# TensorE makes no unit products between the beginning and the end of the search

### What is the reference?

```python
h = _layernorm(x) * (1 + ca) + sa
scores = einsum('bhqd,bhkd->bhqk', q, k) / sqrt(8)      # 16 heads of 8, causal
vals, idx = top_k(scores, 32)                           # per head and query
attn = softmax(scores where in the top 32, else -inf)
x = x + ga * (attn @ v @ Wo.T + bo)
h = _layernorm(x) * (1 + cb) + sb
h1 = silu((h @ w1 + b1) * (h @ w3 + b3))                # 8 experts + 1 shared, hidden 176 each
x = x + gb * (sum over chosen experts of w * (h1 @ w2 + b2) + shared)
```

### What does the change do?

48 unit products placed at 16 places in steps 5 to 15, and the 15 ahead of the score tiles 13 to 27, are left out. The 8 and 2 at the beginning stay. The order of everything else is as it was.

```diff
-KEEP_BUSY = {('c', 0): 8, ('h', 0): 2, ('scores', 13): 1, ('scores', 14): 1, ('scores', 15): 1, ('scores', 16): 1, ('scores', 17): 1, ('scores', 18): 1, ('scores', 19): 1, ('scores', 20): 1, ('scores', 21): 1, ('scores', 22): 1, ('scores', 23): 1, ('scores', 24): 1, ('scores', 25): 1, ('scores', 26): 1, ('scores', 27): 1}
+KEEP_BUSY = {('c', 0): 8, ('h', 0): 2}
 PLACED = {
     "PE": {
-        (3, 1): "bias", (5, 8): "busy4 project0", (5, 20): "busy2 norm0", (7, 5): "rows0", (7, 9): "up", (7, 15): "up", (8, 0): "up",
-        (8, 5): "up up", (8, 15): "down", (8, 19): "down down up up down", (9, 5): "busy3 project1", (9, 11): "norm1",
+        (3, 1): "bias", (5, 8): "project0", (5, 20): "norm0", (7, 5): "rows0", (7, 9): "up", (7, 15): "up", (8, 0): "up",
+        (8, 5): "up up", (8, 15): "down", (8, 19): "down down up up down", (9, 5): "project1", (9, 11): "norm1",
         (10, 0): "down down down up", (10, 5): "up up", (10, 6): "rows1", (10, 19): "down up up down down",
-        (11, 5): "up up down", (11, 19): "down down up up busy3", (12, 5): "down up up down busy2", (12, 19): "down down up down up up busy3",
-        (13, 2): "busy3 project2", (13, 5): "down", (13, 7): "norm2", (13, 19): "down down", (14, 2): "up rows2",
-        (14, 5): "up gather12 up up", (14, 6): "down", (14, 15): "down up up up down up up down up busy4 down",
-        (15, 5): "gather13 down up down down up down up", (15, 15): "down up down up down up up down up down down busy7",
+        (11, 5): "up up down", (11, 19): "down down up up", (12, 5): "down up up down", (12, 19): "down down up down up up",
+        (13, 2): "project2", (13, 5): "down", (13, 7): "norm2", (13, 19): "down down", (14, 2): "up rows2",
+        (14, 5): "up gather12 up up", (14, 6): "down", (14, 15): "down up up up down up up down up down",
+        (15, 5): "gather13 down up down down up down up", (15, 15): "down up down up down up up down up down down",
         (15, 20): "gather14",   
-        (15, 6): "busy2",
-        (13, 0): "busy3",
-        (12, 0): "busy3",
-        (11, 0): "busy3",
-        (9, 0): "busy2",
-        (7, 0): "busy2",
-        (5, 4): "busy2",
         (16, 2): "down",
     },
```

### Where does the old version spend its time?

One profiled execution on the slowest core, in us unless ns is written; L12 is line 12 of the kernel. 1 busy time (PEld: TensorE's weight loads), 2 busy tenths in 40 slices (PEclk: granted clock), 3 DMA queues, 4 the chain that ended last, 5 costly groups with the idle time before them and its releaser, 6 DMA issues.

```text
span 218.0 us, 5268 instructions; the slowest of 8 cores (216.6 to 218.0 us)
## 1 busy us (share of the span) xinstructions
PE 198.2 (91%) x1535; PEld 168.4 (77%) x1535; DVE 200.4 (92%) x781; ACT 150.3 (69%) x455; POOL 142.4 (65%) x328
## 2 busy tenths in 40 slices
PE   7887999898989999899999999989999889889895
PEld 7775877686778887778878778867889779678795
DVE  4799999999999999999999999999999999994362
ACT  2549888546879686778786667477587877864550
POOL 3596989999886783688944743557839737682200
PEclk9999999999999999999999999999999999999988
DMA  4895000000000000000000000000000000000000
GB/s 118 167 284 180 2 3 3 0 0 6 0 0 3 0 2 5 2 0 3 0 0 5 12 2 3 0 0 2 3 2 3 14 0 3 0 0 5 12 0 17
DMA packets 3703, 4.67 MB, mean 21 GB/s; under 512 B 675, under 2 KB 3263, under 8 KB 3674
## 3 DMA queue, kind: packets, MB, share of 16 engines
q1 hardware_dynamic: 3242, 4.07, 7.0%
q10 hardware_dynamic: 432, 0.26, 0.4%
HBM read 4.06 MB, written 0.26 MB: 20 GB/s over the span
## 4 chain that ended last, share of the span: by engine, by line
DVE 40%; PE 14%; ACT 3%; issue 2%; POOL 0%; ACTq 0%
DVE WORK L810 21%; DVE TOPV L801 18%; PE pS L1289 2%; PE pY L1632 2%; ACT LEFT L1056 1%; PE pO L1353 1%; PE F L1610 1%; PE M L1369 1%; PE pT L1610 1%; PE pT L1311 1%; PE pO L1610 1%; PE pT L1297 1%; PE pT L1330 1%; PE M L1353 1%; PE pS L1610 1%
## 5 line engine op out<-in xcount | busy, mean ns | idle before, releaser
L810 DVE MATCH_REPLACE8 WORK<-TOPV,WORK 128x48 f32<-128x48 f32 (+29 forms) x180 | 76.5, 433 | 0.0
L801 DVE MAX8 TOPV<-WORK 128x8 f32<-128x48 f32 (+29 forms) x180 | 70.4, 436 | 0.0
L1353 PE MATMUL pO<-VX,PT 128*128 128x128 f32 x304 | 47.1, 289 | 1.0 <-ACT PT L1068 0.9
L1353 PEld LDWEIGHTS pO<-VX,PT 128*128 128x128 f32 x304 | 38.6, 191 | 4.0 <-ACT PT L1068 2.8
L1289 PE MATMUL pS<-KT,QB 128*128 128x128 f32 (+24 forms) x98 | 36.1, 450 | 3.7 <-ACT VX L1099 1.2
L1042 ACT ACTIVATE SHIFT<-S,NMAX 128x16 f32<-128x16 f32 (+31 forms) x64 | 29.5, 507 | 1.0
L1068 ACT ACTIVATE PT<-pT 128x128 f32<-128x128 f32 (+3 forms) x64 | 27.1, 429 | 2.4 <-PE pT L1330 2.3
L1311 PE MATMUL pT<-w_ident,SHIFT 128*128 128x128 f32 x156 | 28.4, 283 | 0.0
L801 DVE MAX8 TOPV<-S 128x8 f32<-128x16 f32 (+31 forms) x64 | 25.1, 423 | 0.9 <-ACT S L1026 0.8
L810 DVE MATCH_REPLACE8 WORK<-TOPV,S 128x48 f32<-128x48 f32 (+29 forms) x60 | 25.6, 433 | 0.0
L1056 ACT ACTIVATE LEFT<-WORK 128x48 bf16<-128x48 f32 (+29 forms) x59 | 22.2, 424 | 3.3 <-DVE WORK L810 3.2
(11 more groups left out here) (254 smaller groups left out, 416.4 us busy)
## 6 DMA issues: line engine op xcount, KB each, us to landing
w_w<-in_w SPq DMA_DIRECT2D x3, 832.0 KB
xres<-in_x SPq DMA_DIRECT2D x4, 64.0 KB, 2.6
out<-osum SPq DMA_DIRECT2D x4, 64.0 KB, 1.5
xin<-in_x SPq DMA_DIRECT2D x3, 64.0 KB, 3.4
w_sel<-in_sel SPq DMA_DIRECT2D x1, 175.5 KB
w_wmod_cols<-in_wmod_cols ACTq DMA_DIRECT2D x1, 128.0 KB, 3.6
w_wmod_cols<-in_wmod_cols SPq DMA_DIRECT2D x1, 128.0 KB, 3.9
w_wmod_rows<-in_wmod_rows SPq DMA_DIRECT2D x1, 128.0 KB
```

What stands on the lines that cost most here:

```text
L801: dve.max(TOPV[:, slot, k, 8 * r:8 * r + 8], source(st, k, r)).then_inc(s["search"], 1)
L810: dve.match_replace(out=WORK[:, slot, k, 0:n], in_to_replace=TOPV[:, slot, k, 8 * r:8 * r + 8], in_values=source(st, k, r), imm_value=TAKE ...
L1353: ins = pe.matmul(raw, PT[:, H % 2, P * c:P * c + P], VX[:, c, k % NG, :], start=c == 0, stop=c == blocks - 1)
```

### How long did it take before?

| | |
|---|---|
| time, median of 3 runs | 220.16 us (220.11 to 220.36) |
| the profiled execution's own time | 219.76 us |
| its span (slowest of 8 cores) | 218.0 us (cores 216.6 to 218.0) |
| TensorE matmul busy | 198.2 us (91%), 1535 instructions |
| TensorE weight load busy | 168.4 us (77%) |
| VectorE busy | 200.4 us (92%) |
| ScalarE busy | 150.3 us (69%) |
| GpSimd busy | 142.4 us (65%) |
| mean granted TensorE clock, by core | 0.991 to 1.000 |
| chain that ended last | VectorE 40%, TensorE 14%, ScalarE 3% |

### What happened to the run time?

New time over old: 1.0094, so slower.

The changed kernel took 222.15 us (median of 6 runs, 221.69 to 222.93) against 220.31 us (220.11 to 220.65) for the kernel before: ratio 1.0094, interval 1.0069 to 1.0119, 1.8 us slower. The cores spread: their spans in the profiled execution go from 217.4 to 219.8 us, and the granted clock, 0.991 to 1.000 before, is 0.961 to 0.984. Now and then an execution of any of these kernels takes some per cent longer at a lower clock on part of the cores; the ratios leave such executions out. (In the diff above both lines of (15, 5) were copied with one "down" too many: in both kernels they read "gather13 down up down up down up".)

The account below looks back on a forecast made before the run. VectorE's search was taken to set the pace until about 196 us, then TensorE in the tail. From 220.31 us, +1.2 us at the tail less 0.2 of direct gain gave 221.2 us, range 219.6 to 223.4.

Parts of the forecast that it names:

- Step 1: Where the change acts, before the tail: some 18 us less TensorE work, almost none on the path, gains 0 to 0.3 us.
- Step 2: Last hole, over 2 us, right before the tail: the tail begins at half clock, costing +1.2 us.
- Step 3: Holes during the search: a grant dropping to half is hidden by the search, scores being two steps ahead; no cost counted.
- Step 4: Last window of the tail: clock rises from 0.84 towards 1.00, about 1 us shorter, 219.5 us; chance of faster 0.20.

### Why was the prediction right, and where it was not?

The forecast was 221.2 us, slower, because the clock would fall in the holes that the products had filled. It took 222.15 us, within the range (219.6 to 223.4) and in the direction forecast; the rise was 1.8 us and not 1.0, as one step of the argument failed. That it landed so near is in part luck: a loss of 1.5 us and a gain of 0.9 us both stood outside the sum and cancelled in part.

**The main cause** is that without the unit products as fillers TensorE's granted clock falls from 1.00 to 0.50 behind holes of its own work, at 42 and at 190 us, and at both places another engine soon waits for TensorE. On the slowest core VectorE, whose search sets the pace, then stood 1.0 us at 52 us, and the first row sum of the tail came 1.3 us later behind the end of the search. With 8 products put back around 42 to 52 us and 7 at 190 us, and the other 48 still left out, the kernel took 219.45 us, ratio 0.9952 (0.9936 to 0.9967) to the kernel before; so the loss comes from the lack of those 15 and not from the 63 as such. With all 63 in place but 8 columns wide, which keeps every wait, the order and nearly the time that they fill, it took 229.87 to 233.67 us, and in one execution two cores with a mean clock of 0.98 and 0.99 ended at 217 us and two with 0.92 at 228 us: so it is not their pacing of TensorE that matters.

The Trainium skill, page "TensorE: Matmul & The Clock Gate", part 1, says that the throttled clock, half of the full one, is the default and that activity lifts it. This case's trace agrees with the two levels, 1.00 and 0.50, and with the lower one behind a stretch of little work: 0.08 busy us of 2.00 at 190 us, then 0.50.

**Step 1, the direct gain of 18 us less TensorE work is 0 to 0.3 us.** Right. On the four cores whose clock held up to 52 us the search took 187.4 or 187.5 us from its first to its last instruction, against 187.7 us before: 0.2 to 0.3 us less, gained at 88 us, where VectorE no longer waited for the router's logits (0.12 to 0.17 us idle before). The 18 us were too many: TensorE's busy time fell from 198.2 to 190.7 us on the slowest core, and to 186.9 us on one with less of the lower clock.

**Step 2, the clock falls in the last hole and the tail begins at half clock, some +1.2 us.** Right: the hole is 2.20 us long, the clock 0.50 behind it, and the tail begins 0.5 to 1.6 us later over the eight cores, 1.28 us on the slowest. With only the 7 products in that hole put back, this delay was 0.0 us on all eight cores, and the time 220.91 us. With only the 8 products around 42 to 52 us put back, the hole was 2.21 us long and the delay 0.3 to 0.5 us, so its size varies.

**Step 3, falls inside the search are hidden, since the scores are made two steps ahead.** This is the step that failed. The scores were ahead indeed; but VectorE's program also holds the reduction of the router's logits between two searches, and these scores of the router (they choose the experts) come at the end of a chain that passes between GpSimd, TensorE and ScalarE (transposes of the outputs, projection, norm, logits), of which TensorE has several links and no such lead. The fall at 42 us stretched its first link from 2.05 to 3.67 us, and VectorE stood for 1.0 us at 52 us and 0.4 us more at 88 us; the search of the slowest core ended 1.6 us later, 0.1 us of it because it began later. It was to be seen before: TensorE's work in that stretch waited for GpSimd and ScalarE one after the other, and the logits were done only some 0.35 us before VectorE read them (at 51.97 and 52.32 us). With the 8 products there put back alone the kernel took 219.99 us, ratio 0.9987 (0.9973 to 1.0001), and the search ended at 195.9 to 196.8 us on all cores. The term put at nothing was some +1.5 us, the largest one.

**Step 4, the strongest way to the other side: the lowered clock at the end rises towards 1.00 and gives about 1 us.** It came true, with 0.90 us on the slowest core (14.36 to 13.46 us for the last stretch), and it came together with the loss: I had set it against the loss as a rival, and it belonged into the sum. 1.61 + 1.28 - 0.90 = 1.99 us on the slowest core in the two profiled executions, where the medians of the times differ by 1.84.

That the 0.81 came from the amount of matmul work is likely and only half shown: it stands in the last stretch of 4 of 8 cores of the one profiled execution of the kernel before, and of no core in the five profiled executions with fewer or narrower products, all of which took 13.5 us for that stretch on all eight cores. Against it stands that the last product is done by 191 us, and the level appears only at 208.5 us. The Trainium skill, page "TensorE: Matmul & The Clock Gate", part 1, describes a peak-current limit that takes a whole die to 13/16 of the clock once three of its cores run dense matmuls. 13/16 is 0.81, the level seen; but here two cores of each die showed it, and the other two stayed at 1.00 through the same stretch. Only one execution of the kernel before has a trace; in 17 of the 20 later ones the slowest core's mean clock was again below 1.000, at what level is not on record. Which of the 48 products bring it on was not tried.

What stays open too is the size of the loss with the narrow products. The clock fell at 20 us there on two cores. It did so too on one core of the kernel with 8 full products and on three with 15, but there it was back at 0.90 or more from 24 us on. That with the narrow products it stayed at half up to about 50 us, with TensorE always busy, is measured and not explained.

### What carries over to other kernels?

Fillers for the clock are worth having in the few holes behind which someone soon waits for TensorE: here the kernel with 15 of the 63 was 0.8 us faster than the one with all, and the last stretch of its tail 0.9 us shorter. To find the holes, take the fillers out, read the granted clock and the bottleneck engine's idle time in short windows on every core, and put fillers only where both move; a fall such as that at 120 us, which no wait of VectorE follows, needs none. And a buffer two steps deep covers only what runs through it: list every other thing that the bottleneck engine reads from TensorE in its fixed order before calling a delay hidden.

### What did the runs show of the hardware?

- The clock fell on some cores and not on others of the same execution and program: at 42 us on cores 0, 1, 4 and 5, not on 2, 3, 6 and 7, and in the execution with only the last 7 products put back on cores 0 to 5. The time is that of the slowest core, so a fall that some of the cores escape is paid in full.
- Being busy in the profile's sense did not bring the clock back: with the products 8 columns wide TensorE was busy 8.00 of 8.00 us in three windows in a row (24 to 48 us) at 0.50, on two cores. The Trainium skill, page "TensorE: Matmul & The Clock Gate", part 1, says that a sustained busy stretch releases the throttle; the measurement differs, at least for what the profile calls busy.
- A third level, 0.81, appeared at the end of the kernel before, on four cores, and on the slowest one after the change (core 0) a stretch of 13.46 us had lasted 14.36 us with it.
